# Messages of the second graph layer: the two pieces are added on VectorE before the one-hot matmul

## The chip, the core and the metric

The kernel runs on one core of a Trainium2 chip. The metric is the device time of one execution in microseconds (us). Inputs and outputs are fp32, the matmuls too.

## The reference, cut to what matters

The program is a network of two blocks for 625 nodes and 20,000 edges. The edit touches one step of the second block, the equivariant message passing. For an edge with sender features `x0` (64 numbers) and `x1` (64 x 3), edge numbers `sh0`, `sh1[3]` and four learned weights `tpw[0..3]` of 64 numbers each, the messages are summed over the receiving node:

```
m0e = tpw[:, 0] * x0 * sh0 + tpw[:, 3] * einsum('ecx,ex->ec', x1, sh1) * inv3
m1e = tpw[:, 1] * x0 * sh1 + tpw[:, 2] * x1 * sh0          # 3 components of 64
msg0 = segment_sum(m0e, rcv, num_segments=n)
msg1 = segment_sum(m1e, rcv, num_segments=n)
```

A message is 256 numbers: 64 for `m0e` and 3 x 64 for `m1e`. Each of the 192 numbers of `m1e` is a sum of two products. A sum over nodes is linear, so the two products can be added before it or by it.

## The kernel before, in words

The 20,000 edges are sorted by receiver and padded to 160 tiles of 128, an edge on each partition. The work goes in 40 groups of four tiles (`G = 4`). The code is written by hand for each engine, with semaphores between them; the order on an engine is the order in which its instructions are written. The loop has 10 iterations of four groups, `b` = 0 to 3, all unrolled in the first pass. For these inputs only this first pass runs.

In each group:

- GpSimd (`gathers`, line 405) issues four indirect DMAs that fetch the senders' rows into `ee_got`. There are four such buffers. It waits on `free[b]`, the signal that the messages of the group four earlier are made.
- ScalarE (lines 1074, 1075) multiplies the gathered rows by the edge numbers into `ee_prod` and `ee_gs`. It waits for the gather, and for the messages of two groups earlier.
- TensorE makes the learned weights in PSUM, `ee_tp` (`edge_weights`, line 1138: 64 rows, 256 columns), once the messages of two groups earlier are made.
- VectorE (`iteration`, lines 1095 to 1115) makes four one-hot matrices `ee_onehot` from the receivers' numbers (line 1095), waits for the weights and the scaled rows, and makes the message in eight instructions. `u` (line 1105) and `second` (line 1110) are `tpw1 * x0 * sh1`, `first` (lines 1107, 1113) the other products; line 1115 adds the second part of `m0e` into `first` and signals `free[b]`.
- TensorE (`add_up`, lines 1150 and 1153) multiplies each tile's one-hot by its messages and accumulates in PSUM, `ee_sums`: once with `first` (256 columns) and once with `second` (192 columns). The receivers of a group mostly lie in one span of 125 nodes. If they lie in two, the conditional block at line 1150 runs as well.

Each fp32 matmul of the source is two weight loads and two matmuls in the trace. TensorE's order is: weights of group g, then the sums of group g-1, then weights of g+1. At the start of each iteration it also takes one piece of an independent linear attention (`linear.pe`, lines 915 to 953). VectorE has three small pieces of it (lines 1002 to 1006). The sums of the last group stand after two loops that are skipped at run time (lines 375, 376), and VectorE copies `ee_sums` out (line 1121) when they are done.

Of the kernel before, what the change touches and what calls it, by code (L numbers as in the profile page):

```python
# [20 lines left out]
ALU = mybir.AluOpType  # L21
# [4 lines left out]
P = 125  # L26
NT = N // P
D = 256
# [13 lines left out]
C = 64  # L42
# [369 lines left out]
def tile_scalar(a, p, at):  # L412

    return a[:, bass.ds(p, 1), bass.ds(at, 1)].rearrange("e a b -> e (a b)")
# [594 lines left out]
def equivariant_edges(nc, K, table, r, msg_nodes):  # L1009
# [10 lines left out]
    onehot = K.tmp("ee_onehot", [128, 2, G, 2 * P])  # L1020
# [4 lines left out]
    dot = K.tmp("ee_dot", [128, 2, G, C])  # L1025
    first = K.tmp("ee_first", [128, 2, G, D])
    second = K.tmp("ee_second", [128, 2, G, D - C])
    sums = K.psum("ee_sums", [128, CHUNKS * D])
    tp = [K.psum(f"ee_tp{h}", [128, G * D]) for h in range(2)]
    free, filled = ([S[f"{n}{b}"] for b in range(BUFS)] for n in ("free", "filled"))  # L1030
    hot, weights, used, units, scaled, steps = (K.new(f"ee_{n}") for n in ("hot", "weights", "used", "units", "scaled", "steps"))
    zeroed = K.shared("sums_zeroed", 1)
    STEPS = 7

    linear = LinearAttention(nc, K, B["actT"], B["outT"])

    def start(eng):

        return eng.value_load(B["npass"][:], min_val=1, max_val=PASSES) * (2 * LOOPS)
# [7 lines left out]
    def after(eng, sem, count):  # L1047
        if not isinstance(count, int) or count > 0:
            eng.wait_ge(sem, count)

    @K.block.gpsimd
    def _(pool):

        gathers(nc, K, pool, 2, start(pool), table, B["src_idx"], idx, got, free, filled)
# [26 lines left out]
    @K.block.vector  # L1081
    def _(dve):
        base = start(dve)
        nc.vector.memset(sums[:], 0.0).then_inc(zeroed.sem, 1)

        def iteration(p, i):
            for b in range(BUFS):
                h = b % 2
                n = p * LOOPS + i
                g = n * BUFS + b  # L1090
                before = g * STEPS

                after(dve, used, g - 1)
                for k in range(G):
                    last = nc.vector.tensor_scalar(onehot[:, h, k, :], B["iota"][:], tile_scalar(B["dst_rel"], p, i * ITER + b * G + k), None, ALU.is_equal)
                last.then_inc(hot, 1)
                sv = B["sh"][:, bass.ds(i * ITER + b * G, G), 1:4].unsqueeze(3).to_broadcast([128, G, 3, C])
                w = tp[h][:].rearrange("e (k w c) -> e k w c", k=G, w=4)
                one = first[:, h, :, :].rearrange("e k (x c) -> e k x c", x=4)
                two = second[:, h, :, :].rearrange("e k (x c) -> e k x c", x=3)  # L1100
                gv = gs[:, h, :, :].rearrange("e k (x c) -> e k x c", x=4)

                dve.wait_ge(weights, g + 1)
                dve.wait_ge(scaled, g + 1)
                nc.vector.tensor_tensor(u[:, h], w[:, :, 1, :], got[:, b, :, 0:C], ALU.mult).then_inc(steps, 1)
                nc.vector.tensor_tensor(dot[:, h], prod[:, h, :, 0, :], prod[:, h, :, 1, :], ALU.add).then_inc(steps, 1)
                nc.vector.tensor_tensor(one[:, :, 0, :], w[:, :, 0, :], gv[:, :, 0, :], ALU.mult).then_inc(steps, 1)
                dve.wait_ge(steps, before + 2)
                nc.vector.tensor_tensor(dot[:, h], dot[:, h], prod[:, h, :, 2, :], ALU.add).then_inc(steps, 1)
                nc.vector.tensor_tensor(two, u[:, h].unsqueeze(2).to_broadcast([128, G, 3, C]), sv, ALU.mult).then_inc(steps, 1)  # L1110
                dve.wait_ge(steps, before + 4)
                nc.vector.scalar_tensor_tensor(dot[:, h], dot[:, h], inv3, w[:, :, 3, :], ALU.mult, ALU.mult).then_inc(steps, 1)
                nc.vector.tensor_tensor(one[:, :, 1:4, :], w[:, :, 2, :].unsqueeze(2).to_broadcast([128, G, 3, C]), gv[:, :, 1:4, :], ALU.mult).then_inc(steps, 1)
                dve.wait_ge(steps, before + STEPS)
                nc.vector.tensor_tensor(one[:, :, 0, :], one[:, :, 0, :], dot[:, h], ALU.add).then_inc(free[b], 1)  # L1115

        n_pass = segments(dve, K, iteration, linear.dve)

        dve.wait_ge(used, n_pass * GROUPS)
        for t in range(NT):  # L1120
            nc.vector.tensor_copy(msg_nodes[:, t, :], sums[0:P, t * D:t * D + D])

    @K.block.tensor
    def _(pe):
        base = start(pe)
        pe.wait_ge(zeroed.sem, zeroed.base + 1)

        def edge_weights(p, i, b):
            n, h = p * LOOPS + i, b % 2
            if isinstance(p, int):  # L1130
                hidden = r[C * h:C * h + C, (i * BUFS + b) // 2 * 512:(i * BUFS + b) // 2 * 512 + 512]
            else:
                hidden = rs[C * h:C * h + C, :]
                pe.wait_ge(units, (n - LOOPS) * BUFS + b + 1)

            messages_made(pe, base, n, b, 2)
            for k in range(G):
                last = nc.tensor.matmul(tp[h][:, k * D:k * D + D], hidden[:, 128 * k:128 * k + 128], B["m4"][C * h:C * h + C, :],  # L1138
                                        start=(k % 2 == 0), stop=True, tile_position=(C * h, 0), skip_group_check=True)
            last.then_inc(weights, 1)  # L1140

        def add_up(n, b):
            h = b % 2
            at, spans = group_place(K, pe, n * BUFS + b)
            pe.wait_ge(hot, n * BUFS + b + 1)
            messages_made(pe, base, n, b, 0)
            with pe.If(spans > 0):
                for k in range(G):
                    for part, skip in ((first, 0), (second, C)):
                        nc.tensor.matmul(sums[0:P, bass.ds(at + D + skip, D - skip)], onehot[:, h, k, P:2 * P], part[:, h, k, :], start=False, stop=False, skip_group_check=True)  # L1150
            for k in range(G):
                for part, skip in ((first, 0), (second, C)):
                    last = nc.tensor.matmul(sums[0:P, bass.ds(at + skip, D - skip)], onehot[:, h, k, 0:P], part[:, h, k, :], start=False, stop=False, skip_group_check=True)  # L1153
            last.then_inc(used, 1)

        def iteration(p, i):
            for b in range(BUFS):
                edge_weights(p, i, b)

                n = p * LOOPS + i  # L1160
                if b >= 1:
                    add_up(n, b - 1)
                elif not isinstance(n, int) or n >= 1:
                    add_up(n - 1, BUFS - 1)

        n_pass = segments(pe, K, iteration, linear.pe)
        add_up(n_pass * LOOPS - 1, BUFS - 1)


# [959 lines left out]
```

## Time and profile before

| | |
|---|---|
| median of 3 runs | 1374.11 us (1362.44 to 1374.26) |
| profiled execution, span | 1369.5 us |
| TensorE matmul busy | 1122.7 us (82%) |
| VectorE busy | 524.2 us (38%) |
| GpSimd busy | 496.0 us (36%) |
| ScalarE busy | 397.9 us (29%) |
| the stage of the edit | 772 to about 1028 us of the span |

The profiled execution is listed by its span alone; it lies 4.6 us under the median. The shares of busy time are means over stages with different limits. For this edit what counts is the stage from 772 us on, and within it who waits for whom in one group.

### The profile page before, as it was taken

The numbers are of one execution on the slowest core, as the hardware profiler recorded it, in microseconds if no ns is written. First come the engines' busy times: TensorE is split into PE (matmuls) and PEld (weight loads), VectorE is DVE, ScalarE is ACT, GpSimd is POOL, SyncE is SP. The second block draws the span as 40 slices with busy tenths as digits, with TensorE's granted clock in tenths as the row PEclk, the third lists the DMA queues.
The fourth block names the chain that finished last, engine by engine and source line by source line (L and its number), as shares of the span: only waits on it lengthen the run. The fifth ranks groups of instructions, "written<-read, shape, count | busy, mean of one in ns | idle before, by whom it ended". The sixth has DMA issues, their size and how long they took to land. (4 is left out here: it accounts for less than half of the span.)

```text
span 1369.5 us, 14102 instructions
## 1 busy us (share of the span) xinstructions
PE 1122.7 (82%) x4266; PEld 778.6 (57%) x4267; DVE 524.2 (38%) x1401; ACT 397.9 (29%) x1092; POOL 496.0 (36%) x530
## 2 busy tenths in 40 slices
PE   0877899987957998965898599999967699669992
PEld 0344566664425665644466478888853356547771
DVE  3143122121222221214322288898855643242222
ACT  0112111201111222201220287897833143211110
POOL 0005776672047666751000376676600000021102
PEclk9997787786968789996899599999986655579996
DMA  8442333331343233331000133333300077311102
GB/s 211 123 144 88 105 101 97 91 106 43 107 158 104 85 93 96 100 86 61 0 1 0 60 103 94 90 101 90 92 16 1 0 206 197 108 32 35 32 24 68
DMA packets 61101, 114.60 MB, mean 84 GB/s; under 512 B 11564, under 2 KB 39536, under 8 KB 60600
## 3 DMA queue, kind: packets, MB, share of 16 engines
q0 software_dynamic: 24336, 66.49, 17.1%
q1 hardware_dynamic: 36293, 46.87, 11.8%
q8 instruction: 55, 0.90, 0.3%
q14 instruction: 33, 0.27, 0.1%
q10 hardware_dynamic: 384, 0.07, 0.0%
HBM read 99.01 MB, written 14.39 MB: 83 GB/s over the span
## 5 line engine op out<-in xcount | busy, mean ns | idle before, releaser
L405 POOL DMA_INDIRECT e_got<-table,rel_idx x320 | 303.9, 950 | 301.3 <-issue 274.5
L405 POOL DMA_INDIRECT ee_got<-table,src_idx x160 | 157.5, 984 | 187.0 <-issue 170.8
L467 DVE TENSOR_SCALAR e_onehot<-iota,dst_rel 128x250 f32<-128x250 f32 x320 | 98.0, 369 | 300.2 <-PE e_sums L433 300.2
L433 PE MATMUL e_sums<-e_got,e_onehot 128*125 128x256 f32 x640 | 178.6, 440 | 32.6 <-DMA e_got<-table,rel_idx 27.7
L433 PEld LDWEIGHTS e_sums<-e_got,e_onehot 128*125 128x125 f32 x640 | 135.4, 219 | 88.3 <-issue 64.8
L1074 ACT ACTIVATE ee_prod<-ee_got,sh 128x64 f32<-128x64 f32 x480 | 130.2, 334 | 59.0 <-DVE ee_first L1115 35.0
L1153 PE MATMUL ee_sums<-ee_first,ee_onehot 128*125 128x256 f32 x320 | 102.2, 402 | 17.1 <-issue 10.6
L632 ACT ACTIVATE ta_w<-ta_score,taylor_a 125x313 f32<-125x313 f32 x80 | 41.7, 522 | 225.0 <-PE ta_score L610 224.9
L320 PE MATMUL t_ps<-wide_weights,actT 128*125 128x512 f32 x160 | 74.1, 627 | 12.8 <-PEq L1946 12.8
L878 PE MATMUL e_en_ps<-edge_units,m 128*128 128x512 f32 (+1 forms) x120 | 83.1, 846 | 0.0
L610 PE MATMUL ta_score<-mix_qkT 32*125 32x313 f32 (+1 forms) x160 | 65.9, 546 | 20.2 <-DVE e_sums L460 20.1
L1138 PE MATMUL ee_tp<-m,edge_units 64*128 64x256 f32 x320 | 81.3, 402 | 0.0
L1153 PE MATMUL ee_sums<-ee_second,ee_onehot 128*125 128x192 f32 x320 | 80.3, 333 | 0.0
L1075 ACT ACTIVATE ee_gs<-ee_got,sh 128x256 f32<-128x256 f32 x160 | 78.9, 493 | 0.0
L1153 PEld LDWEIGHTS ee_sums<-ee_first,ee_onehot 128*125 128x125 f32 x320 | 56.2, 194 | 29.4 <-issue 29.4
L1562 POOL IOTA di_own_row<- 125x1 f32 x1 | 0.1, 133 | 196.1 <-POOLq L1946 196.1
L1138 PEld LDWEIGHTS ee_tp<-m,edge_units 64*128 64x128 f32 x320 | 58.0, 193 | 17.4 <-issue 9.7
L1153 PEld LDWEIGHTS ee_sums<-ee_second,ee_onehot 128*125 128x125 f32 x320 | 61.9, 193 | 9.9
L620 PEld LDWEIGHTS ta_py<-mix_v,ta_w 125*125 125x125 f32 x400 | 55.7, 220 | 16.7 <-issue 16.4
L320 PEld LDWEIGHTS t_ps<-wide_weights,actT 128*125 128x125 f32 x160 | 31.7, 200 | 54.1 <-issue 54.1
L883 ACT ACTIVATE edge_units<-e_en_ps 128x512 f32<-128x512 f32 x60 | 35.8, 597 | 89.8 <-PE e_en_ps L878 89.8
L620 PE MATMUL ta_py<-mix_v,ta_w 125*125 125x33 f32 x400 | 59.0, 303 | 0.0
(363 smaller groups left out, 1526.8 us busy)
## 6 DMA issues: line engine op xcount, KB each, us to landing
experts_w<-e_dram SPq DMA_DIRECT2D x16, 682.0 KB
table<-t_stage SPq DMA_DIRECT2D x10, 1000.0 KB
e_got<-table,rel_idx POOLq DMA_INDIRECT x320, 2.8
experts_w<-e_dram SPq DMA_DIRECT2D x8, 570.0 KB
wide_weights<-W_dram SPq DMA_DIRECT2D x4, 1024.0 KB, 12.8
ee_got<-table,src_idx POOLq DMA_INDIRECT x160, 2.8
expert_results<-mx_y SPq DMA_DIRECT2D x17, 128.0 KB, 1.7
wide_weights<-f_dram SPq DMA_DIRECT2D x1, 2048.0 KB, 7.5
```

The lines of the kernel that those rows point to most:

```text
L320: last = nc.tensor.matmul(PS[n % 4][0:P, 0:2 * D], xT[:, c, nodes(t)], W[:, c, 2 * g:2 * g + 2, :].rearrange("p r d -> p (r d)"), start=(c ...
L405: nc.gpsimd.indirect_dma_start(got[:, b, k, :], None, table, bass.IndirectOffsetOnAxis(ap=at[k], axis=0)).then_inc(filled[b], 16)
L433: last = nc.tensor.matmul(sums[0:P, bass.ds(at, D)], onehot(k)[:, 0:P], rows(k), start=False, stop=False, skip_group_check=True)
L467: last = nc.vector.tensor_scalar(onehot[:, b, k, :], B["iota"][:], tile_scalar(B["dst_rel"], p, i * ITER + b * GROUP + k), None, ALU.is_equal)
L610: nc.tensor.matmul(self.score[n % 2][:, 0:hi - lo], kT, self.qkT[at:at + HD0, blk, lo:hi], start=True, stop=True, tile_position=(at, 0)).t ...
L620: last = nc.tensor.matmul(self.py[:, m * (HD0 + 1):(m + 1) * (HD0 + 1)], self.w[:, j % 2, k, nodes(m)], self.v1[:, k, self.first + j, :], ...
L632: nc.scalar.activation(self.w[:, slot % 2, m, lo:hi], self.score[n % 2][:, 0:hi - lo], ACT.Square, bias=K.buf["taylor_a"][:]).then_inc(sel ...
L878: nc.tensor.matmul(ps[b][:], K.buf["m123"][0:rows_in, layer, :], self.r[0:rows_in, cols], start=True, stop=True).then_inc(self.made[b], 1)
L1074: nc.scalar.activation(prod[:, h, k, x, :], got[:, b, k, C * (x + 1):C * (x + 2)], ACT.Copy, scale=sh[:, x + 1:x + 2])
L1075: last = nc.scalar.activation(gs[:, h, k, :], got[:, b, k, :], ACT.Copy, scale=sh[:, 0:1])
L1138: last = nc.tensor.matmul(tp[h][:, k * D:k * D + D], hidden[:, 128 * k:128 * k + 128], B["m4"][C * h:C * h + C, :], start=(k % 2 == 0), st ...
L1153: last = nc.tensor.matmul(sums[0:P, bass.ds(at + skip, D - skip)], onehot[:, h, k, 0:P], part[:, h, k, :], start=False, stop=False, skip_g ...
```

## The change

VectorE gets a ninth message instruction: it adds `second` into the last 192 columns of `first`, in place, and this instruction now signals `free[b]`. TensorE multiplies each one-hot by `first` alone. The number of steps that VectorE counts per group goes from 7 to 8, and the old last instruction now waits for six steps, not for all seven.

```diff
-    STEPS = 7
+    STEPS = 8
...
+                dve.wait_ge(steps, before + 6)
+                nc.vector.tensor_tensor(one[:, :, 0, :], one[:, :, 0, :], dot[:, h], ALU.add).then_inc(steps, 1)
                 dve.wait_ge(steps, before + STEPS)
-                nc.vector.tensor_tensor(one[:, :, 0, :], one[:, :, 0, :], dot[:, h], ALU.add).then_inc(free[b], 1)
+                nc.vector.tensor_tensor(one[:, :, 1:4, :], one[:, :, 1:4, :], two, ALU.add).then_inc(free[b], 1)
...
             with pe.If(spans > 0):
                 for k in range(G):
-                    for part, skip in ((first, 0), (second, C)):
-                        nc.tensor.matmul(sums[0:P, bass.ds(at + D + skip, D - skip)], onehot[:, h, k, P:2 * P], part[:, h, k, :], start=False, stop=False, skip_group_check=True)
+                    nc.tensor.matmul(sums[0:P, bass.ds(at + D, D)], onehot[:, h, k, P:2 * P], first[:, h, k, :], start=False, stop=False, skip_group_check=True)
             for k in range(G):
-                for part, skip in ((first, 0), (second, C)):
-                    last = nc.tensor.matmul(sums[0:P, bass.ds(at + skip, D - skip)], onehot[:, h, k, 0:P], part[:, h, k, :], start=False, stop=False, skip_group_check=True)
+                last = nc.tensor.matmul(sums[0:P, bass.ds(at, D)], onehot[:, h, k, 0:P], first[:, h, k, :], start=False, stop=False, skip_group_check=True)
             last.then_inc(used, 1)
```

## Rows read from the trace of the kernel before

**Rows 1.** Busy time by stretch: each engine busy (instructions), PEclk, DMA share, GB/s.

```profile
120.00:320.00 200.00, 183.09 (x651) 126.80 (x649) 44.71 (x144) 31.22 (x59) 144.43 (x153) 0.78 0.35 101
800.00:1005.00 205.00, 205.00 (x979) 168.66 (x978) 180.77 (x435) 170.03 (x592) 136.86 (x139) 1.00 0.32 91
```

**Rows 2.** TensorE in one steady group: start us, us, instruction.

```profile
858.18 1.99 PE L1138 MATMUL ee_tp<-m,edge_units 64*128 64x256 f32 x8
860.10 0.70 PE L1153 MATMUL ee_sums<-ee_first,ee_onehot 128*125 128x256 f32 x2
860.63 0.49 PE L1153 MATMUL ee_sums<-ee_second,ee_onehot 128*125 128x192 f32 x2
860.96 0.59 PE L1153 MATMUL ee_sums<-ee_first,ee_onehot 128*125 128x256 f32 x2
861.39 0.49 PE L1153 MATMUL ee_sums<-ee_second,ee_onehot 128*125 128x192 f32 x2
```

**Rows 3.** VectorE in the same group, with the wait in brackets.

```profile
858.59 0.42 DVE L1115 TENSOR_TENSOR ee_first<-ee_first,ee_dot 128x256 f32<-128x256 f32 x1
858.93 1.12 DVE L1095 TENSOR_SCALAR ee_onehot<-iota,dst_rel 128x250 f32<-128x250 f32 x4
860.21 0.42 DVE L1105 TENSOR_TENSOR ee_u<-ee_tp,ee_got 128x256 f32<-128x256 f32 x1 [0.15 <-PE ee_tp L1138]
...
861.55 0.95 DVE L1110 TENSOR_TENSOR ee_second<-ee_u,sh 128x768 f32<-128x768 f32 x1
862.42 0.41 DVE L1112 SCALAR_TENSOR_TENSOR ee_dot<-ee_dot,ee_tp 128x256 f32<-128x256 f32 x1
862.75 0.95 DVE L1113 TENSOR_TENSOR ee_first<-ee_tp,ee_gs 128x768 f32<-128x768 f32 x1
863.73 0.42 DVE L1115 TENSOR_TENSOR ee_first<-ee_first,ee_dot 128x256 f32<-128x256 f32 x1
```

**Rows 4.** VectorE at the stage's start, two message ends with no wait between.

```profile
787.76 0.42 DVE L1115 TENSOR_TENSOR ee_first<-ee_first,ee_dot 128x256 f32<-128x256 f32 x1
...
792.80 0.42 DVE L1115 TENSOR_TENSOR ee_first<-ee_first,ee_dot 128x256 f32<-128x256 f32 x1
```

**Rows 5.** Instructions of a line: duration ns min/median/max, first and last start.

```profile
L1115 DVE TENSOR_TENSOR ee_first<-ee_first,ee_dot x40: 424/425/427, 787.8 to 1010.3; 128x256 f32<-128x256 f32 x40
L1150 PE MATMUL ee_sums<-ee_first,ee_onehot x32: 379/379/481, 829.9 to 969.7; 128*125 128x256 f32 x32
L1002 DVE TENSOR_REDUCE la_top<-la_k x1: 797/797/797, 852.3 to 852.3; 128x1 f32<-128x625 f32 x1
```

**Rows 6.** The stage's end, by time: the last group's sums and the copy.

```profile
1005.14 0.43 DVE L1115 TENSOR_TENSOR ee_first<-ee_first,ee_dot 128x256 f32<-128x256 f32 x1
...
1009.45 0.49 PE L1153 MATMUL ee_sums<-ee_second,ee_onehot 128*125 128x192 f32 x2
1020.55 1.21 PE L1153 MATMUL ee_sums<-ee_first,ee_onehot 128*125 128x256 f32 x2 [10.60 <-issue]
...
1026.43 1.75 DVE L1121 COPY total<-ee_sums 125x256 f32<-125x256 f32 x5 [15.72 <-PE ee_sums L1153]
```

**Rows 7.** TensorE early in the stage, at half clock, by time.

```profile
788.60 1.21 PE L1153 MATMUL ee_sums<-ee_first,ee_onehot 128*125 128x256 f32 x2 [6.50 <-DVE ee_first L1115]
...
790.25 1.06 PE L1153 MATMUL ee_sums<-ee_first,ee_onehot 128*125 128x256 f32 x2
791.10 0.84 PE L1153 MATMUL ee_sums<-ee_second,ee_onehot 128*125 128x192 f32 x2
```

**Rows 8.** A short stretch of the first layer's edge stage, columns as in Rows 1.

```profile
138.00:144.00 6.00, 6.00 (x13) 3.41 (x12) 0.00 (x0) 1.43 (x3) 4.47 (x6) 0.52 0.35 103
```

**Rows 9.** VectorE and GpSimd near 831 us, by time.

```profile
831.32 0.95 DVE L1110 TENSOR_TENSOR ee_second<-ee_u,sh 128x768 f32<-128x768 f32 x1
...
831.50 1.58 POOL L405 DMA_INDIRECT ee_got<-table,src_idx  x1 [0.30 <-issue]
```

**Rows 10.** The page's costliest groups: count, busy us, mean ns, idle before.

```profile
L405 POOL DMA_INDIRECT ee_got<-table,src_idx x160 | 157.5, 984 | 187.0 <-issue 170.8
```

## The prediction

> **What bounds the kernel now.** I read the busy time by stretch first, because the page's shares are means over stages. From 800 to 1005 us TensorE is busy all 205 us at the full clock, and VectorE 181 of 205 [rows 1]. So TensorE sets the pace there, and VectorE is close behind. The order of time for one group says how close. The last instruction of a group's message starts 5.14 us after that of the group before (858.59 to 863.73), and in these 5.14 us VectorE stands still for 0.15 us only, waiting for the weights [rows 3]. At the stage's start, where nothing holds it, the same chain takes 5.04 us [rows 4]. The reader should see two engines that would each need about 5 us for a group, not one bound and one with room. The 40 messages take (1010.3 - 787.8) / 39 = 5.71 us on average [rows 5]. The excess over 5.14 is TensorE's: four groups cross a span and run 8 more pairs (32 matmuls of `first` at line 1150 [rows 5]), the attention pieces come between, and the first sums run at half clock [rows 7].
>
> **What TensorE loses.** In steady state a tile's two matmuls of `first` hold it 0.43 us (860.96 to 861.39) and the two of `second` 0.33 us (860.63 to 860.96) [rows 2]. Four tiles give back 4 x 0.33 = 1.3 us a group, as much again in the four that cross. The sums then need 0.53 + 3 x 0.43 = 1.8 us and about 0.1 us to start what follows, the weights 1.92 us (858.18 to 860.10): 3.8 us a group, for which it now takes 5.14.
>
> **What VectorE gains.** Before, line 1113 to the end of the chain was: 0.98 us until line 1115 starts (862.75 to 863.73: the 0.95 us of line 1113, and 0.03 us because 1115 waited for it), then 0.34 us until the one-hots start (858.59 to 858.93). Line 1115 now waits for line 1112 only, so it follows line 1113 after 0.87 us, as 1112 follows 1110, which has the same size (861.55 to 862.42) [rows 3]. The new instruction waits for it: 0.42 + 0.03 = 0.45 us. It is an fp32 operation of 768 elements with both inputs in SBUF like line 1110, so 0.95 us long, and the next one starts 0.87 us after it. New sum 0.87 + 0.45 + 0.87 = 2.19, old sum 0.98 + 0.34 = 1.32: **0.87 us more a group**. VectorE's own chain is now between 5.14 - 0.15 - 0.07 = 4.92 us (the wait gone, and the overlap of neighbours that it prevented) and the 5.04 us of [rows 4]. I take 4.98, so the new period is 4.98 + 0.87 = 5.85 us, with 5.79 to 5.91 as its ends.
>
> **The path through the stage.** With TensorE at full clock VectorE sets every period, and TensorE's extras (crossing groups, attention pieces) fall into its idle 2 us. A crossing group needs 1.8 + 3.8 = 5.6 us, still under 5.85. That is why the loss is far smaller than 40 x 0.87.
>
> - First message: +0.9 us.
> - From it to the last message but one, 38 periods. Before: 787.76 to 1005.14 = 217.4 us [rows 4, 6]. Now: 38 x 5.85 = 222.3 us (220.0 to 224.6). That is +4.9 us (+2.6 to +7.2).
> - Line 1002 and what hangs on it, 0.80 us [rows 5] and some 0.1, was hidden behind TensorE and is no more: +0.9 us.
> - The tail. The last group's sums do not wait for the last message but for TensorE's way through the two skipped loops: the last sums before them start at 1009.45, the next at 1020.55, though the last message was ready at 1010.7, and the copy comes at 1026.43 [rows 5, 6]. This way begins when the sums of group 38 are issued. Now these end 1009.6 - 1005.56 = 4.1 us after message 38, since the weights of group 39 and 1.3 us of `second` stand before or in them. In the changed kernel the weights were made while TensorE waited, so it is 0.4 us of reaction (788.18 to 788.60 [rows 4, 7]) and 1.5 us to the last matmul's start, 1.9 us: -2.2 us. The last sums run at half clock (the pair at 1020.55 takes as long as the one at 788.60 [rows 6, 7]). There `first` holds TensorE 0.85 us a tile (790.25 to 791.10 [rows 7]). Without `second` they need 4 x 0.85 + 0.35 = 3.75 us, not 1026.43 - 1020.55 = 5.88: -2.1 us. Together -4.3 us.
>
> At full clock this is 0.9 + 4.9 + 0.9 - 4.3 = **+2.4 us**, with ends 0 and +5.
>
> **The clock.** TensorE will stand still some 2 us in each 5.85, which it does nowhere between 800 and 1005 us now. In the first layer's edge stage it has holes (183 of 200 us busy) and is granted 0.78 of the full clock on average, against 1.00 here [rows 1]. That is a mixture of the two levels, 2.4 and 1.2 GHz; for a while it is the lower one almost alone, 0.52 [rows 8]. At 1.2 GHz a group costs 8 x 0.425 for the sums, as much for the weights (equal columns), and 0.4 of gaps: 7.2 us, over VectorE's 5.85 [rows 7]. But the weights of the next group are ready about 0.4 + 1.8 + 0.1 + 1.9 + 0.2 = 4.4 us after a message and wanted after 5.85 + 1.1 = 6.95 us, 2.5 us later. So the first group at half clock costs 3.4 + 3.4 - 3.7 - 2.5 = 0.6 us, each further one in a row 7.2 - 5.85 = 1.35 us. And TensorE is then fully busy, which is how it left the lower level before: at 790 us it was on it with matmul after matmul [rows 7], from 800 us on it is at 1.00 [rows 1]. The least is 0. The most, if the clock is as in the first stage (44% of some 230 us at the lower level), is 100 us / 7.2 x 1.35 = 19 us. I take 4 us, six or seven single groups, since I expect the spells to be short. The sum is 2.4 + 4 = **+6.4 us**. The profiled execution (1369.5 us) lies 4.6 us under the median of 1374.1, which I take as the base: 1374.1 + 6.4 = 1380.5, so 1380.
>
> The Trainium skill, TensorE: Matmul & The Clock Gate, Part 1, says that the throttled state is the default and that activity of the array releases it. By that alone, with TensorE active in every group, the full clock would stay and the sum would be 2.4 us, 1376.5. The trace of the first edge stage speaks against so simple a reading, since TensorE is active there too and has 0.78 [rows 1].
>
> **Rivals.**
>
> 1. *The clock falls often* (slower). Place: the sums and weights of lines 1153 and 1138. Price: up to 19 us for the 4, so 1374.1 + 2.4 + 19 = 1396. It decides once the clock costs over 11 us (1374.1 + 2.4 + 11 = 1387.8, 1% over): eight or so of the 40 groups at half clock in long spells. For it: 0.78 in the other stage. Against: that stage also holds the Taylor attention's matmuls over 32 of the 128 rows (its heads have 32 features), this one has none so thin; and a spell heals itself. Chance 0.19.
>
> 2. *The gathers become the bound* (slower). GpSimd needs 4 x (0.98 + 0.30) = 5.1 us a group [rows 9, 10], 0.7 under the new period. A gather that overlaps line 1110 took 1.58 us, where the mean is 0.98 [rows 9, 10]; the new instruction is a second one of that kind. Two at this price in every group make 5.1 + 2 x 0.6 = 6.3 us: 38 x 0.45 = 17 us more than my 1380, 1397. For it: the slow gather and its neighbour on VectorE. Against: with a mean of 0.98, few of the 160 can be near 1.58. Chance 0.04. The Trainium skill, GPSIMD Engine Reference, section 1, names the cause: GpSimd shares its SBUF interfaces with VectorE, with contention when a VectorE instruction has two SBUF inputs. The trace agrees for line 1110.
>
> 3. *The add is nearly free* (faster). If the period stayed at 4.98 us, the stage would take 38 x 0.87 = 33 us less than in my sum, about 1347. VectorE has no idle time in which to hide it [rows 3]. Together with a lucky median this gets 0.04.
>
> 4. *No visible change in where the time goes*: the new instruction is done in the 0.15 us that VectorE waits and in half its length, and the groups stay at 5.14 us with TensorE idle beside. 1374, inside my range. Chance 0.03.
>
> My own case, 1371 to 1388, has 0.70.
>
> **Numbers.** 1% of 1374.1 is 13.7 us, about what a measurement of this kernel can tell from no change, with three runs that lie 12 us apart. Within 1% (1360.4 to 1387.8): my case, rival 4 and the mild part of rivals 1 and 2, 0.75. Slower: 0.20. Faster: 0.05. The range for 8 in 10 goes from 1368 (full clock, lower end of the period, a low median) to 1395 (rival 1 nearly whole).
>
> **What the changed profile would show.** VectorE without waits between 800 and 1005 us, at 5.8 to 5.9 us between the starts of the message's last instruction, crossing groups included. The new instruction at 0.95 us. TensorE waiting for it, some 2 us a group, busy about 70% and no longer 100%. The granted clock in that stretch under 1.00, between 0.80 and 0.97. The way through the skipped loops unchanged at 10.9 us from matmul to matmul, and the last sums 2.1 us shorter. I am wrong if VectorE still waits for TensorE in most groups (then the clock or my reading of its chain), if the gathers end idle times of ScalarE (then rival 2), or if the period is under 5.7 us.

## The result and the profile after

Over 11 runs of each kernel side by side the changed kernel takes 1379.82 us in the median (1372.52 to 1387.72) and the kernel before 1369.91 (1359.23 to 1374.26). The ratio is 1.008, with a 95% interval of 1.0057 to 1.0103: slower by 9.9 us, where +6.4 was forecast. The profiled executions have spans of 1375.7 and 1369.5 us. Two more executions of the changed kernel (1385.3, 1384.2) and one more of the kernel before (1370.3) were profiled. They are needed, since the first pair hides half of the loss. But the two more of the changed kernel (1387.1 and 1385.9 us as runs) lie at the slow end of its 11, and the first (1377.5) somewhat under their median.

The busy time by stretch is read first, columns as in [rows 1].

```profile
800.00:1005.00 205.00, 169.60 (x627) 123.28 (x627) 201.07 (x448) 161.19 (x561) 154.39 (x139) 0.88 0.32 90
903.00:909.00 6.00, 3.91 (x16) 2.84 (x16) 5.97 (x14) 4.57 (x16) 4.53 (x4) 1.00 0.28 81
909.00:915.00 6.00, 5.38 (x16) 3.83 (x16) 5.96 (x14) 4.57 (x16) 4.48 (x6) 0.72 0.31 87
990.00:996.00 6.00, 6.00 (x15) 4.21 (x15) 5.97 (x14) 5.23 (x20) 4.78 (x5) 0.50 0.31 89
```

The first row answers to the second of [rows 1]. VectorE went from 181 to 201 us of 205 and is the bound. TensorE is busy 170 us (83%, where some 70% was forecast), and part of that is only the lower clock: in the six microseconds from 903 the same 16 matmuls hold it 3.9 us as against 5.4 from 909, and at 0.50 fifteen fill the whole stretch.

VectorE in one steady group, by time (start us, us, instruction), for [rows 3]:

```profile
901.17 0.95 DVE L1113 TENSOR_TENSOR ee_first<-ee_tp,ee_gs 128x768 f32<-128x768 f32 x1
902.04 0.41 DVE L1115 TENSOR_TENSOR ee_first<-ee_first,ee_dot 128x256 f32<-128x256 f32 x1
902.48 0.96 DVE L1117 TENSOR_TENSOR ee_first<-ee_first,ee_second 128x768 f32<-128x768 f32 x1
903.36 1.12 DVE L1095 TENSOR_SCALAR ee_onehot<-iota,dst_rel 128x250 f32<-128x250 f32 x4
904.39 0.42 DVE L1105 TENSOR_TENSOR ee_u<-ee_tp,ee_got 128x256 f32<-128x256 f32 x1
...
908.24 0.96 DVE L1117 TENSOR_TENSOR ee_first<-ee_first,ee_second 128x768 f32<-128x768 f32 x1
```

From line 1117 to line 1117 it is 5.76 us, with no wait in between. From 1113 to the one-hots it is 2.19 us (901.17 to 903.36), which is the forecast to the hundredth. One group earlier this piece takes 2.24 us (895.21 to 897.45), and its one-hots 1.27 us instead of 1.12.

Who waits for whom from 790 to 1010 us (waiting engine and line, releaser, us in total, times, longest):

```profile
ACT ee_prod L1074 <- DVE ee_first L1117: 43.6, 33, 2.6
PE ee_sums L1153 <- DVE ee_first L1117: 38.7, 21, 7.4
DVE ee_u L1105 <- PE ee_tp L1140: 2.7, 4, 1.2
```

TensorE and ScalarE wait for the new instruction, and VectorE waits for TensorE four times in 40 groups, 2.7 us in all. The lines of a whole stage give the pace: the first message instruction of each group, line 1105, before and after (columns as in [rows 5]).

```profile
L1105 DVE TENSOR_TENSOR ee_u<-ee_tp,ee_got x40: 409/424/426, 784.2 to 1006.8; 128x256 f32<-128x256 f32 x40
```

```profile
L1105 DVE TENSOR_TENSOR ee_u<-ee_tp,ee_got x40: 403/411/425, 784.2 to 1017.4; 128x256 f32<-128x256 f32 x40
```

The 39 intervals take 222.6 us before and 233.2 after. In what follows this is called the **walk**. The stage's end after the change, on TensorE and VectorE, by time:

```profile
1016.95 1.99 PE L1153 MATMUL ee_sums<-ee_first,ee_onehot 128*125 128x256 f32 x8 [1.84 <-DVE ee_first L1117]
...
1021.25 0.96 DVE L1117 TENSOR_TENSOR ee_first<-ee_first,ee_second 128x768 f32<-128x768 f32 x1
1022.62 3.53 PE L1153 MATMUL ee_sums<-ee_first,ee_onehot 128*125 128x256 f32 x8 [3.68 <-DVE ee_first L1117]
...
1026.19 1.75 DVE L1123 COPY total<-ee_sums 125x256 f32<-125x256 f32 x5 [3.98 <-PE ee_sums L1153]
```

The copy of the sums starts at 1026.19, before at 1026.43 [rows 6]. In this pair the edge stage is thus no longer than before, although the walk is 10.6 us longer: the end gave 10.9 us back. The last sums, at 1022.62, wait for the last message (1021.25 + 0.96) and no longer for the way through the skipped loops. The 6 us between the spans lie **behind** the copy. TensorE on the first two products of the node stage that follows, before:

```profile
1032.85 4.62 PE L1210 MATMUL eq_ps<-eq_mT,c 64*64 64x313 f32 x16 [0.66 <-ACT eq_mT L1235]
1037.30 4.38 PE L1219 MATMUL eq_ps<-gnn_hT,c 64*64 64x313 f32 x16
```

and after:

```profile
1032.37 8.59 PE L1210 MATMUL eq_ps<-eq_mT,c 64*64 64x313 f32 x16 [0.66 <-ACT eq_mT L1235]
1040.75 8.54 PE L1219 MATMUL eq_ps<-gnn_hT,c 64*64 64x313 f32 x16
```

Nothing in the diff touches these lines. The same 32 matmuls take 17.1 us and not 9.0. The stretch from 1032 to 1038 us shows why, before and after:

```profile
1032.00:1038.00 6.00, 5.34 (x20) 2.50 (x20) 2.86 (x4) 4.55 (x11) 0.00 (x0) 0.95 0.01 3
```

```profile
1032.00:1038.00 6.00, 5.63 (x11) 2.55 (x12) 2.70 (x4) 2.70 (x7) 0.00 (x0) 0.50 0.00 0
```

The granted clock is 0.50, the lower of its two levels, where before it was 0.95. Nor does steady work bring it back here. Two later stretches after the change:

```profile
1038.00:1044.00 6.00, 6.00 (x13) 2.61 (x12) 1.83 (x4) 2.87 (x6) 0.00 (x0) 0.50 0.00 0
1050.00:1056.00 6.00, 6.00 (x13) 2.64 (x12) 1.88 (x8) 2.48 (x6) 0.00 (x0) 0.50 0.00 0
```

From 1038 to 1056 us TensorE is busy all the time, with these matmuls of 64 rows, and stays at 0.50.

### The profile page after: what moved, and what is told of

It is laid out like the page before. It is cut to its first block and busy times, and to the rows that moved or that the text cites. A ratio compares the mean times of both kernels' runs of the same rounds, so it can differ in the third digit from the quotient of the medians.

```text
span 1375.7 us, 13394 instructions
## 1 busy us (share of the span) xinstructions
PE 1109.5 (81%) x3914; PEld 745.3 (54%) x3915; DVE 558.4 (41%) x1441; ACT 398.2 (29%) x1092; POOL 513.8 (37%) x530
## 3 DMA queue, kind: packets, MB, share of 16 engines
q1 hardware_dynamic: 36293, 46.87, 11.8%
## 5 line engine op out<-in xcount | busy, mean ns | idle before, releaser
L405 POOL DMA_INDIRECT ee_got<-table,src_idx x160 | 175.0, 1094 | 178.3 <-issue 164.4
L1153 PE MATMUL ee_sums<-ee_first,ee_onehot 128*125 128x256 f32 x320 | 98.0, 460 | 46.9 <-DVE ee_first L1117 44.2
L1153 PEld LDWEIGHTS ee_sums<-ee_first,ee_onehot 128*125 128x125 f32 x320 | 68.2, 223 | 72.6 <-issue 61.5
L632 ACT ACTIVATE ta_w<-ta_score,taylor_a 125x313 f32<-125x313 f32 x80 | 41.7, 522 | 219.3 <-PE ta_score L610 219.1
L878 PE MATMUL e_en_ps<-edge_units,m 128*128 128x512 f32 (+1 forms) x120 | 88.7, 897 | 0.0
L1140 PE MATMUL ee_tp<-m,edge_units 64*128 64x256 f32 x320 | 85.7, 418 | 0.0
L1140 PEld LDWEIGHTS ee_tp<-m,edge_units 64*128 64x128 f32 x320 | 61.3, 205 | 25.3 <-issue 16.8
L620 PEld LDWEIGHTS ta_py<-mix_v,ta_w 125*125 125x125 f32 x400 | 59.8, 234 | 16.3 <-issue 16.0
L620 PE MATMUL ta_py<-mix_v,ta_w 125*125 125x33 f32 x400 | 63.0, 316 | 0.0
L1708 POOL DMA_INDIRECT mx_got<-flat_rows,moe_token_of x17 | 16.4, 965 | 97.8 <-PE mx_tb L1755 79.7
L610 PEld LDWEIGHTS ta_score<-mix_qkT 32*125 32x125 f32 x160 | 31.3, 216 | 39.3 <-issue 28.3
```

Source lines behind the costliest of these rows:

```text
L405: nc.gpsimd.indirect_dma_start(got[:, b, k, :], None, table, bass.IndirectOffsetOnAxis(ap=at[k], axis=0)).then_inc(filled[b], 16)
L610: nc.tensor.matmul(self.score[n % 2][:, 0:hi - lo], kT, self.qkT[at:at + HD0, blk, lo:hi], start=True, stop=True, tile_position=(at, 0)).t ...
L620: last = nc.tensor.matmul(self.py[:, m * (HD0 + 1):(m + 1) * (HD0 + 1)], self.w[:, j % 2, k, nodes(m)], self.v1[:, k, self.first + j, :], ...
L878: nc.tensor.matmul(ps[b][:], K.buf["m123"][0:rows_in, layer, :], self.r[0:rows_in, cols], start=True, stop=True).then_inc(self.made[b], 1)
L1153: last = nc.tensor.matmul(sums[0:P, bass.ds(at, D)], onehot[:, h, k, 0:P], first[:, h, k, :], start=False, stop=False, skip_group_check=True)
```

## The experiments

Three words for all: the walk is as above, the clock is the mean from 800 to 1005 us, and the nodes' time is that from the copy to the end of the node stage. "Period" is from one message's last instruction to the next in groups that no other work disturbs. The tail is from the end of the walk to the copy of the sums.

| kernel | ratio to before (95%) | walk | clock | gather, mean ns | nodes |
|---|---|---|---|---|---|
| before, twice | 1 | 222.6, 222.4 | 1.00, 1.00 | 984, 983 | 41.7, 41.8 |
| after, three times | 1.0080 (1.0057 to 1.0103) | 233.2, 241.0, 240.8 | 0.88, 0.82, 0.82 | 1094, 1075, 1075 | 47.4, 47.4, 47.4 |
| TensorE's half alone | 0.9841 (0.9792 to 0.9889) | 208.8 | 0.92 | 998 | 47.0 |
| VectorE's half alone | 1.0120 (1.0076 to 1.0163) | 239.6 | 1.00 | 1090 | 47.2 |
| after, TensorE's holes filled | 1.0071 (1.0047 to 1.0095) | 232.1 | 0.98 | 1086 | 42.2 |
| one group in four changed | 1.0011 (0.9985 to 1.0037) | 226.1 | 0.98 | 1030 | 40.5 |
| after, add on half the tiles | 0.9973 (0.9941 to 1.0005) | 221.6 | 0.89 | 1047 | 47.1 |
| last groups alone changed | 1.0011 (0.9981 to 1.0040) | 224.7 | 0.99 | 985 | 42.1 |
| after, lighter wait | 1.0112 (1.0064 to 1.0161) | 236.5 | 0.85 | 1158 | 48.2 |
| two tiles of four added | 0.9965 (0.9931 to 0.9998) | 218.0 | 0.98 | 1078 | 47.0 |
| one tile of four added | 0.9953 (0.9925 to 0.9981) | 215.6 | 1.00 | 1035 | 45.1 |

### TensorE's half alone

The changed kernel without VectorE's ninth instruction, so the products in `second` are missing from the output.

```diff
-    STEPS = 8
+    STEPS = 7
...
-                dve.wait_ge(steps, before + 6)
-                nc.vector.tensor_tensor(one[:, :, 0, :], one[:, :, 0, :], dot[:, h], ALU.add).then_inc(steps, 1)
                 dve.wait_ge(steps, before + STEPS)
-                nc.vector.tensor_tensor(one[:, :, 1:4, :], one[:, :, 1:4, :], two, ALU.add).then_inc(free[b], 1)
+                nc.vector.tensor_tensor(one[:, :, 0, :], one[:, :, 0, :], dot[:, h], ALU.add).then_inc(free[b], 1)
```

> Only TensorE's half of the change: one matmul pair a tile instead of two, VectorE's ninth instruction left out (so the product tpw1*x0*sh1 is made but not in the output). If VectorE's chain sets the pace once TensorE has room (my theory), the period is VectorE's own 4.98 to 5.04 us, 38 periods take 190 to 192 us against 217.4 before, and the whole is 30 to 38 us under the kernel before. If the gathers set the pace instead (rival: GpSimd needs 4 x (0.98 + 0.30) = 5.1 us and more), the period is 5.1 to 5.4 us with ScalarE waiting for DMA, 15 to 25 us under. If the 7 us step at the skipped loops is gone because this kernel's TensorE program is short, the gap there is under 4 us.

Measured: 1349.53 us, and the walk of line 1105:

```profile
L1105 DVE TENSOR_TENSOR ee_u<-ee_tp,ee_got x40: 404/412/425, 786.5 to 995.3; 128x256 f32<-128x256 f32 x40
```

The walk falls to 208.8 us, with periods of 4.90 to 5.05: VectorE's own chain, put at 4.98 (4.92 to 5.04) in the prediction. The expectation of the whole is missed all the same: 38 periods take 203.8 us and not 190 to 192, and the kernel is 18 us faster and not 30 to 38. VectorE's chain alone would make the walk 39 x 4.98 = 194 us. Of the 15 us over that, 12 stand in seven groups at a mean clock of 0.50 to 0.78, which take 6.0 to 7.4 us. The list of waits, one of the seven, and a group at full clock:

```profile
DVE ee_u L1105 <- PE ee_tp L1138: 12.3, 9, 2.4
```

```profile
798.40:805.80 7.40, 7.40 (x17) 4.96 (x17) 4.97 (x12) 6.69 (x24) 5.57 (x7) 0.50 0.36 104
813.00:817.90 4.90, 4.35 (x18) 3.25 (x19) 4.83 (x12) 2.40 (x10) 2.83 (x3) 1.00 0.29 80
```

VectorE has 5 us of work in both groups, but at half clock it waits for TensorE's weights. Behind the copy this kernel is another 12 us longer than the kernel before (355.7 against 343.0 and 344.7 us); why is not known, beyond the 5 us of the nodes.

### VectorE's half alone

The changed kernel adds into a tile that nobody reads, and TensorE still multiplies both pieces.

```diff
+    unread = K.tmp("ee_unread", [128, G, 3, C])
...
-                nc.vector.tensor_tensor(one[:, :, 1:4, :], one[:, :, 1:4, :], two, ALU.add).then_inc(free[b], 1)
+                nc.vector.tensor_tensor(unread[:], one[:, :, 1:4, :], two, ALU.add).then_inc(free[b], 1)
...
-                last = nc.tensor.matmul(sums[0:P, bass.ds(at, D)], onehot[:, h, k, 0:P], first[:, h, k, :], start=False, stop=False, skip_group_check=True)
+                for part, skip in ((first, 0), (second, C)):
+                    last = nc.tensor.matmul(sums[0:P, bass.ds(at + skip, D - skip)], onehot[:, h, k, 0:P], part[:, h, k, :], start=False, stop=False, skip_group_check=True)
```

> Only VectorE's half: the ninth instruction adds the pieces into a tile that nobody reads, TensorE still multiplies both. Theory: VectorE's period of 5.88 us meets TensorE's 5.14 plus its extras in four crossing groups and in the attention pieces; 38 periods take 225 to 234 us against 217.4, the clock stays at 0.97 to 1.00 since TensorE is nearly full, the whole is 8 to 16 us over the kernel before. Rival (the price is not VectorE's): under 3 us. On the end of the stage: if the long branch of 7 us at the skipped loops comes from TensorE's program being long (it is as long as before here), the matmul before the loops and the one after stay 10.9 us apart; if it comes from TensorE's sequencer having had no idle time to run ahead, it is gone here, 2 to 6 us apart.

Measured: 1386.73 us. Its stretch and its walk:

```profile
800.00:1005.00 205.00, 192.80 (x914) 157.38 (x913) 195.42 (x435) 157.35 (x547) 148.65 (x135) 1.00 0.31 87
```

```profile
L1106 DVE TENSOR_TENSOR ee_u<-ee_tp,ee_got x40: 404/414/426, 789.2 to 1028.8; 128x256 f32<-128x256 f32 x40
```

The walk is 17.0 us longer, with periods of 5.76 to 5.96, the same as in the changed kernel. So in undisturbed groups the period of the changed kernel is VectorE's, also with TensorE's full work beside it. Here the clock is 1.00, and the extra comes from the groups that cross a span: they take 7.6 to 8.2 us, since TensorE has both products to do in them. The two halves, -13.8 and +17.0, do not add up to the whole (+10.6 to +18.4): each group goes at the pace of the engine that is slower in it.

### The changed kernel and the kernel before again

No edit; one more execution of each, and later a third of the changed kernel.

> The changed kernel once more, for a second trace. If the 5.3 us that its node stage (line 1201 to the last projection) lost against the kernel before is chance of the clock, that stage can take about 42 us here instead of 47; if it follows from the change, 47 again. The edge stage's periods stay at 5.76 to 5.96 us and the copy comes 21 to 24 us after message 38 no more, but about 11.

> The kernel before once more. Edge stage: 38 periods in 216 to 219 us, clock 1.00, and the two long branches (3.3 and 7.1 us) again at the skipped loops, if they belong to the kernel. Node stage 42 us if the clock there follows from the kernel, 42 or 47 if it is chance.

> The changed kernel a third time. In its two traces so far the 38 periods took 227 and 235 us and the node stage 47.4 us both times. If the half clock in the edge stage is chance, the periods take 226 to 236 us again, anywhere between; if the node stage's 47 us belong to this kernel, 47 again, and 42 would show that it is chance there too. No long branch at the skipped loops.

Measured: 1387.13 and 1385.92 us for the changed kernel, 1372.07 for the one before. The stretch and the walk of the changed kernel's second profile:

```profile
800.00:1005.00 205.00, 174.46 (x606) 127.45 (x605) 194.66 (x434) 158.26 (x550) 147.76 (x136) 0.82 0.31 88
```

```profile
L1105 DVE TENSOR_TENSOR ee_u<-ee_tp,ee_got x40: 404/412/426, 785.9 to 1026.9; 128x256 f32<-128x256 f32 x40
```

The clock is lower than in the first profile and the walk 7.8 us longer; the third profile repeats it (0.82, 240.8). And of the kernel before, TensorE at the stage's end:

```profile
1015.59 0.49 PE L1153 MATMUL ee_sums<-ee_second,ee_onehot 128*125 128x192 f32 x2
1019.86 1.21 PE L1153 MATMUL ee_sums<-ee_first,ee_onehot 128*125 128x256 f32 x2 [3.78 <-issue]
```

Its way through the two skipped loops is 4.3 us between matmuls, where it was 11.1 in the first profile [rows 6]. It is the same kernel, so 7 us of the first profile's tail are chance of the execution. The trace's records of branches, which no view lists, have one of 7.06 us there, and the second execution lacks it; one of over 3 us is in both. The three traces of the changed kernel have neither. In the changed kernel the tail is 8.8 us in all three, before 19.7 and 12.8.

### TensorE's holes filled

The changed kernel with three matmuls of zeros behind the weights in three of four groups.

```diff
+    zero = K.tmp("ee_zero", [128, D])
...
+        nc.vector.memset(zero[:], 0.0)
...
+                    for _ in range(3):
+                        nc.tensor.matmul(sums[0:P, 0:D], B["ident"][:, 0:P], zero[:], start=False, stop=False, skip_group_check=True)
```

> The changed kernel with three matmuls that add zeros behind the weights of three groups in four, to fill TensorE's idle time. If the lower clock costs what I put down for it, the granted clock from 800 to 1005 us goes from 0.88 to 0.97 or more, the long periods (7.19, 6.93, 6.31) shrink to 6.0 or less and the stage gets 2 to 5 us shorter than in the changed kernel. If the clock is harmless because VectorE covers it, the periods stay as they are, or get longer by the filler (up to 5 us slower in crossing groups). Neither says that the time goes below the kernel before by more than 1%.

Measured: 1377.5 us. Its stretch and walk:

```profile
800.00:1005.00 205.00, 188.49 (x791) 141.26 (x790) 202.28 (x451) 162.49 (x565) 153.78 (x141) 0.98 0.32 91
```

```profile
L1107 DVE TENSOR_TENSOR ee_u<-ee_tp,ee_got x40: 404/411/426, 790.1 to 1022.2; 128x256 f32<-128x256 f32 x40
```

The filling brings the clock back to 0.98, so it is TensorE's holes that cost it. Of the three long periods of the changed kernel's first profile, 7.19 and 6.93 us are 5.91 now, as expected. The third, a crossing group's 6.31, is 6.66, and one more crossing group takes 6.63. The walk is 232.1 us, between 1.1 and 8.9 less than in the three profiles of the changed kernel, near VectorE's own 39 x 5.88 + 0.9 = 230.2 us (the 0.9 is line 1002). The node stage too has its former 42.2 us. Yet the time is not clearly better than that of the changed kernel (the intervals overlap), and the filler is itself work for TensorE. So the clock is a part of the loss, between 3 and 11 us of walk in the three profiles, beside the 7.7 us (230.2 - 222.5) of VectorE's longer chain; which part is the larger over many runs is not shown.

### One group in four changed

Only `b = 0` adds on VectorE; the other three groups of an iteration are as before.

```diff
+    MERGED = (0,)
...
+                if b in MERGED:
+                    dve.wait_ge(steps, before + 6)
+                    nc.vector.tensor_tensor(one[:, :, 0, :], one[:, :, 0, :], dot[:, h], ALU.add).then_inc(steps, 1)
+                    dve.wait_ge(steps, before + STEPS)
+                    nc.vector.tensor_tensor(one[:, :, 1:4, :], one[:, :, 1:4, :], two, ALU.add).then_inc(free[b], 1)
...
+            parts = ((first, 0),) if b in MERGED else ((first, 0), (second, C))
```

> The add on VectorE in one group of four only, the one before which TensorE takes its attention piece; the other three as before. If the period is the larger of two means (TensorE 5.71 - 1.3/4 = 5.38, VectorE 4.98 + 0.87/4 = 5.20), 38 periods take 203 to 208 us against 217.4 and the whole is 8 to 14 us under the kernel before. If with two buffers the engines can't average over groups (rival), each merged group costs VectorE 0.7 us that TensorE's other three groups don't give back, and the time is within 3 us of the kernel before.

Measured: 1368.72 us, walk 226.1. By the starts of line 1106, an undisturbed changed group takes 5.8 to 6.0 us and the others 4.9 to 5.0, against 5.14 before; the crossing ones stay at 8.17. Three groups at a mean clock of 0.73 to 0.78 take 6.4 to 6.6 us. What the unchanged groups win, the changed ones and these three lose. The 8 to 14 us that averaging over the groups would give are not there; the ratio is 1 within its interval, as the rival had it.

### The new instruction on half of the tiles

The changed kernel adds `second` in two of a group's four tiles; for the other two it is missing from the output.

```diff
-                nc.vector.tensor_tensor(one[:, :, 1:4, :], one[:, :, 1:4, :], two, ALU.add).then_inc(free[b], 1)
+                nc.vector.tensor_tensor(one[:, 0:2, 1:4, :], one[:, 0:2, 1:4, :], two[:, 0:2], ALU.add).then_inc(free[b], 1)
```

> The changed kernel with the new instruction on two of the four tiles only (384 elements instead of 768, so half of the second products is not in the output). If VectorE's chain sets the period, it falls by about 0.4 us to 5.35 to 5.55 us, 38 periods take 207 to 213 us, and the whole is 10 to 16 us under the changed kernel. If the wait for the instruction ahead and not its length is what costs (rival), the period falls by under 0.1 us.

Measured: 1365.27 us, walk 221.6, periods 5.44 to 5.63. The instruction itself in the grouped lines from 800 to 1005 us (count, busy us, mean ns, idle before):

```profile
L1117 DVE TENSOR_TENSOR ee_first<-ee_first,ee_second 128x384 f32<-128x384 f32 x36 | 20.1, 558 | 1.2
```

It is 0.40 us shorter than 0.96 us, and the period falls by nearly as much. So the length of this one instruction goes into the period. 38 periods take 216.2 us, over the 207 to 213 expected: two groups in a spell at half clock take 6.9 and 7.7 us.

### The last groups alone changed

The kernel before, with the add on VectorE in groups 36 to 38 alone.

```diff
+                final = isinstance(p, int) and i == LOOPS - 1
+                merged = final and b < BUFS - 1
...
+                if merged:
+                    dve.wait_ge(steps, before + 6)
+                    nc.vector.tensor_tensor(one[:, :, 0, :], one[:, :, 0, :], dot[:, h], ALU.add).then_inc(steps, 1)
+                    dve.wait_ge(steps, before + 8)
+                    nc.vector.tensor_tensor(one[:, :, 1:4, :], one[:, :, 1:4, :], two, ALU.add).then_inc(free[b], 1)
```

> The kernel before, with the add on VectorE in groups 36 to 38 alone. If TensorE's idle time ahead of the skipped loops is what takes the long branches away, the gap there falls from 10.9 to 2 to 5 us for 2 to 3 us more in the three groups: 5 to 8 us under the kernel before. If the idle time must be there through the whole stage (rival), the gap stays near 10.9 and the time is 1 to 3 us over the kernel before.

Measured: 1371.27 us. The three groups take 5.80, 5.76 and 5.76 us, the tail 11.7 us where the kernel before has 19.7 and 12.8, and the ratio is 1 within its interval. The 5 to 8 us expected are not there. The walk is 2.1 us longer; whether the tail gained anything can't be told from chance, with two profiles of the kernel before that lie 7 us apart.

### The lighter wait

The new instruction waits for the seventh step, and no longer for the eighth, which it does not read.

```diff
-                dve.wait_ge(steps, before + STEPS)
+                dve.wait_ge(steps, before + STEPS - 1)
```

> The changed kernel with the new instruction waiting for seven steps, not eight: it needs lines 1113 and 1110, not line 1115 ahead of it. If this wait stands in VectorE's chain as I priced it (0.45 us from start to start instead of 0.34), the period falls by 0.1 us to 5.65 to 5.85, 38 periods get 4 us shorter, and the time 2 to 5 us less than the changed kernel. If the wait is covered by the instruction before (rival), nothing moves: within 2 us of the changed kernel.

Measured: 1381.49 us. VectorE by time:

```profile
902.03 0.42 DVE L1115 TENSOR_TENSOR ee_first<-ee_first,ee_dot 128x256 f32<-128x256 f32 x1
902.36 0.96 DVE L1117 TENSOR_TENSOR ee_first<-ee_first,ee_second 128x768 f32<-128x768 f32 x1
903.23 1.13 DVE L1095 TENSOR_SCALAR ee_onehot<-iota,dst_rel 128x250 f32<-128x250 f32 x4
...
908.00 0.96 DVE L1117 TENSOR_TENSOR ee_first<-ee_first,ee_second 128x768 f32<-128x768 f32 x1
```

The wait for the instruction right in front costs 0.44 - 0.33 = 0.11 us a group, and the steady period falls from 5.76 to 5.64. The time does not follow: 2 to 5 us less than the changed kernel were expected, and the ratio of 1.0112 (1.0064 to 1.0161) shows no gain. The walk of 236.5 us lies between those of the changed kernel's three profiles (233.2 to 241.0), with a clock of 0.85 and groups of 6.8 to 7.9 us in the spells at half clock. A faster VectorE alone does not take away TensorE's holes.

### Two tiles of four, and one tile of four

What the first experiments point to: VectorE adds the pieces of `ADDED` tiles of a group, and TensorE multiplies those once and the others twice. With the lighter wait.

```diff
+    ADDED = 2
...
-                dve.wait_ge(steps, before + STEPS)
-                nc.vector.tensor_tensor(one[:, :, 1:4, :], one[:, :, 1:4, :], two, ALU.add).then_inc(free[b], 1)
+                dve.wait_ge(steps, before + STEPS - 1)
+                nc.vector.tensor_tensor(one[:, 0:ADDED, 1:4, :], one[:, 0:ADDED, 1:4, :], two[:, 0:ADDED], ALU.add).then_inc(free[b], 1)
...
-                last = nc.tensor.matmul(sums[0:P, bass.ds(at, D)], onehot[:, h, k, 0:P], first[:, h, k, :], start=False, stop=False, skip_group_check=True)
+                for part, skip in ((first, 0), (second, C))[:1 if k < ADDED else 2]:
+                    last = nc.tensor.matmul(sums[0:P, bass.ds(at + skip, D - skip)], onehot[:, h, k, 0:P], part[:, h, k, :], start=False, stop=False, skip_group_check=True)
```

> Two of the four tiles are added on VectorE (384 elements), the other two still multiplied twice; light wait. If each engine's own sum sets the pace, VectorE needs 5.3 to 5.5 us a group and TensorE 5.14 - 0.65 = 4.5 plus its extras (5.05 on average): 38 periods take 203 to 212 us, against 217.4 before and 227.4 changed, the clock stays over 0.97, and the whole is 5 to 15 us under the kernel before. If gains in the edge stage are given back by the later stages (rival, as the 5 us of the node stage), it ends within 4 us of the kernel before.

> One of the four tiles added on VectorE (192 elements), three multiplied twice; light wait. VectorE 5.1 to 5.3 us a group, TensorE 5.14 - 0.33 = 4.8 plus extras (5.4 on average): 38 periods take 205 to 212 us, crossing groups still show (7 us and over), and the whole is 4 to 12 us under the kernel before; under the rival it is within 4 us of it.

Measured: 1361.05 and 1361.57 us beside 1368.72 of the kernel before. Both are a little faster than it, by 0.35% and 0.47%, and than the changed kernel; the interval of the second (0.9925 to 0.9981) is the clearer one. The medians, 7.7 and 7.2 us under, are within what was expected, and the rival is partly true too: behind the copy both are 2 to 5 us longer than the kernel before. With one tile (`ADDED = 1`), the stretch and two instructions of the grouped lines:

```profile
800.00:1005.00 205.00, 201.24 (x934) 161.97 (x934) 194.80 (x489) 174.29 (x607) 150.12 (x144) 1.00 0.34 94
```

```profile
L1106 DVE TENSOR_TENSOR ee_u<-ee_tp,ee_got 128x256 f32<-128x256 f32 x37 | 15.4, 415 | 4.8 <-PE ee_tp L1141 4.3 <-ACT ee_gs L1076 0.4
...
L1118 DVE TENSOR_TENSOR ee_first<-ee_first,ee_second 128x192 f32<-128x192 f32 x38 | 13.2, 346 | 0.0
```

TensorE is busy 201 of 205 us and VectorE 195, TensorE has hardly any holes and a clock of 1.00, and VectorE's new instruction takes 0.35 us a group. The walk is 215.6 us, 7 less than before.

## Why the prediction was right, and where it was not

**The bound and its period: right.** VectorE was to set every period at 5.85 us (5.79 to 5.91). The changed kernel shows 5.76 to 5.96 with a mean of 5.88, and VectorE's half alone shows the same with a busy TensorE. The terms inside were right too: 2.19 us from line 1113 to the one-hots, 0.96 us for the new instruction (0.95), VectorE's own chain 4.98. Crossing groups were to hide in VectorE's period, and at full clock they do (5.8 to 6.0 us); in a spell at the lower clock one takes 8.1.

**The clock: the mechanism right, the size too small.** It was put at 4 us. The walk minus 39 x 5.88 + 0.9 = 230.2 us gives 3.0, 10.8 and 10.6 us in the three profiles, 8.1 on average. The failed point is "six or seven single groups, since I expect the spells to be short", at 0.6 us each. In the second profile the count holds and the price does not. VectorE waits for the weights, and two neighbouring groups are:

```profile
DVE ee_u L1105 <- PE ee_tp L1140: 8.9, 7, 2.2
```

```profile
821.90:828.80 6.90, 6.90 (x17) 4.55 (x15) 5.83 (x14) 5.86 (x22) 4.88 (x5) 0.50 0.34 99
828.80:836.90 8.10, 8.10 (x34) 6.71 (x33) 5.82 (x13) 5.74 (x21) 4.85 (x5) 0.69 0.29 82
```

Seven groups at a mean clock of 0.50 to 0.69 take 6.9 to 8.1 us. Together they are 10.4 us over 5.88 each, 1.5 us a group. Six of them stand in pairs: the spells are longer than single groups, so more of them comes when the weights' slack of 2.5 us is used up. And the two longest hold an attention piece and a crossing, which fit into VectorE's period at full clock only. At a mean of 0.82 the lower level holds (1 - 0.82) x 2 = 36% of 205 us, 74 us; the rest of it falls in groups where the slack covers it, as foreseen.

The Trainium skill, TensorE: Matmul & The Clock Gate, Part 1, says that the array's activity releases the throttled state. Filling the holes does bring 0.98. But TensorE is active in every group of the changed kernel and has 0.82 to 0.88, so the simple reading that the prediction weighed, full clock and +2.4 us, is refuted here. Nor is a fully busy TensorE always the way out of the lower level, as the prediction took from the start of the stage: the nodes' matmuls keep it busy for 18 us at 0.50.

**The tail: the size near, half of the mechanism wrong.** "-2.2" and "-2.1" make -4.3 us. Against the second profile of the kernel before it is 8.8 - 12.8 = -4.0. The second half is right: the last sums take 3.6 us instead of 5.8. The first half is luck. The last sums were to go on waiting for TensorE's way through the skipped loops, at 10.9 us. After the change they start 0.4 us after the last message in all three profiles, so they wait for VectorE and the way is hidden. In the kernel before, that way takes 4.1 us in the second profile where the first has 10.9 (between the starts of single matmuls). A wait that is seen in one execution only was taken for the kernel's.

**The term that was missing: the next stage, +5.7 us.** From the copy to the end of the span it is 349.5, 349.6 and 349.5 us after, 343.0 and 344.7 before. The node stage has +5.6 of it, by TensorE's clock on lines 1210 and 1219; what follows it differs by 0.1. The prediction ended at the copy. Why the clock falls there one time and not the other is open. In the table the nodes take about 42 us or less with the kernel before, the filled one, the one changed in one group of four, and the one changed in its last groups. They take 47 or 48 with the others, though VectorE's half alone had a clock of 1.00 all along, and one tile of four lies between. So it is not the mean clock of the stage before; what it is was not settled.

**The sum.** In the profiles (mean of three against mean of two): walk +15.8, tail -7.5, behind the copy +5.7, together +14.1; what lies ahead of the walk differs by -2.2, where the two profiles of the kernel before alone lie 6.3 us apart. That leaves +11.8 in the spans, where the medians of 11 runs have +9.9. The forecast of +6.4 was near for a mixed reason: the clock and the missing stage cost 9.8 us more than was put down, and the tail, by the long way of one profile in two, hid 3.2 of that.

**The rivals.** The first, the clock falling often, was partly real: it would have decided from 11 us of clock cost on, and the three profiles have 3.0, 10.8 and 10.6. The second, the gathers, did not come: they did get slower (984 to 1094 ns), but in the changed kernel's first profile

```profile
ACT ee_prod L1074 <- DMA ee_got<-table,src_idx: 1.0, 1, 1.0
```

in the list of waits is the only time that ScalarE waited for one (twice, 1.6 us, in the second). The nearly free add (4.98 us) and the unchanged period (5.14 us) are ruled out by 5.88.

## What to carry to other kernels

When two engines are within a few per cent of each other, moving a whole step from one to the other may only change which one is the bound; price the step on the engine that takes it first, and try a part of it if it can be divided. Here a quarter (with the lighter wait) gave 0.5%, and the whole cost 0.8%. An engine that gets holes may lose clock, in this stage and in the next, so the sum must not end where the edit ends. Profile the kernel before twice before a wait at a stage's edge is counted as its own.

## What the hardware showed that was not expected

- **Gathers beside VectorE.** The mean indirect gather of this stage takes 984 and 983 ns before and 1094, 1075 and 1075 ns after, with one more VectorE instruction of two SBUF inputs per group. It is 998 ns with TensorE's half of the change and 1090 with VectorE's half, so it goes with the instruction. In the changed kernel's first trace the 77 gathers that run beside line 1110 or 1117 for over 0.2 us take 1226 ns in the mean, the other 83 take 971. With the lighter wait, which packs VectorE tighter, it is 1158 ns. The page's costliest groups of the changed kernel have it, and one slow gather by time:

```profile
L405 POOL DMA_INDIRECT ee_got<-table,src_idx x160 | 175.0, 1094 | 178.3 <-issue 164.4
```

```profile
887.97 1.90 POOL L405 DMA_INDIRECT ee_got<-table,src_idx  x1 [0.30 <-issue]
```

  The Trainium skill, GPSIMD Engine Reference, section 1, says that GpSimd shares its SBUF interfaces with VectorE and contends with VectorE instructions of two SBUF inputs. The trace agrees; here the mean rises by 9 to 18%.
- **The clock of a stage that nobody touched** fell from 0.95 to 0.50 for two products of 64 rows, 5.6 us, three times out of three, and did not rise in 18 us of unbroken work.
- **A wait for the instruction right in front** on VectorE costs 0.11 us from start to start (0.33 to 0.44), since otherwise neighbours overlap (0.42 us each, started 0.33 apart).
- **The way through two skipped loops** on TensorE took 11.1 us in one execution and 4.3 in another of the same kernel.
